# Operands laid out transposed by the host, a quantiser staggered by column group, and last products cut into 328 and 368 columns

**Profile.** The page is one execution under the profiler, slowest core; times in us unless marked ns, Lnnn a source line. Parts: engine busy times, 40 slices in busy tenths (PEclk is TensorE's granted clock), DMA queues, the critical chain, the costliest instruction groups (busy, mean ns, idle before and its releaser), DMA issues.

```text
span 128.0 us, 2115 instructions
## 1 busy us (share of the span) xinstructions
PE 121.6 (95%) x711; PEld 105.3 (82%) x711; DVE 80.9 (63%) x224; ACT 56.1 (44%) x126; POOL 42.0 (33%) x45
## 2 busy tenths in 40 slices
PE   5999999999996899999999999999999999999991
PEld 5997579999995799997999996787777777778780
DVE  0689799996999989999922304383435352546700
ACT  4329916886926998189321202022222122223202
POOL 2055997971289941996800000000000000000000
PEclk9999599999999869999999999999999999999999
DMA  2999561054489950000013000103302121202022
GB/s 42 294 377 362 145 103 22 11 55 68 71 121 401 299 124 0 0 0 5 0 39 65 13 0 5 39 0 116 109 17 95 31 97 26 82 0 82 0 82 82
DMA packets 20174, 11.14 MB, mean 87 GB/s; under 512 B 15453, under 2 KB 15709, under 8 KB 20165
## 3 DMA queue, kind: packets, MB, share of 16 engines
q1 hardware_dynamic: 20164, 11.02, 32.1%
HBM read 7.18 MB, written 2.10 MB: 72 GB/s over the span
## 4 chain that ended last, share of the span: by engine, by line
PE 64%; SPq 15%; DVE 6%; DMA 5%; issue 4%; ACT 3%; POOL 1%; ACTq 0%
PE ps L681 19%; PE ps L844 18%; PE ps L833 10%; PE ps L880 5%; PE ps L857 4%; SPq L270 4%; DMA ids_labeler<-in_itok_B 3%; PE ps L810 3%; SPq L268 3%; SPq L272 3%; SPq L274 3%; PE ps L856 2%; DVE level_sum L570 2%; DVE level_sum L566 2%; DMA a<-in_L_cond_A 2%
## 5 line engine op out<-in xcount | busy, mean ns | idle before, releaser
L844 PE MATMUL ps<-p3c_w_then_r,xt_split 128*128 128x512 f32 (+1 forms) x108 | 26.4, 376 | 0.0
L681 PE MATMUL ps<-qc_split,w_split 128*128 128x344 f32 x144 | 24.8, 335 | 0.7 <-POOL w_split L361 0.6
L681 PEld LDWEIGHTS ps<-qc_split,w_split 128*128 128x128 f32 x144 | 24.2, 200 | 1.1 <-POOL w_split L361 0.9
L844 PEld LDWEIGHTS ps<-p3c_w_then_r,xt_split 128*128 128x128 f32 x108 | 17.8, 189 | 2.5
L404 ACT ACTIVATE ps<-level_sum,step 128x512 f32<-128x512 f32 x24 | 16.1, 690 | 4.5 <-DVE level_sum L566 3.5
L570 DVE SCALAR_TENSOR_TENSOR level_sum<-normalized,thr,ps 128x512 f32<-128x512 f32 x24 | 16.9, 738 | 0.7 <-ACT ps L404 0.3
L681 PE MATMUL ps<-p3c_w_then_r 128*128 128x324 f32 x96 | 14.4, 310 | 0.0
L681 PEld LDWEIGHTS ps<-p3c_w_then_r 128*128 128x128 f32 x96 | 14.3, 188 | 0.0
L833 PE MATMUL ps<-p3c_w_then_r,xt_split 128*128 128x272 f32 x96 | 13.9, 294 | 0.0
L833 PEld LDWEIGHTS ps<-p3c_w_then_r,xt_split 128*128 128x128 f32 x96 | 12.6, 188 | 1.4 <-issue 1.2
L514 DVE TENSOR_TENSOR p3c_w_then_r<-ps,p3c_w_then_r 128x344 fp32r<-128x344 f32 (+2 forms) x18 | 9.2, 541 | 7.2 <-ACT p3c_w_then_r L398 7.1
(11 more groups left out here) (121 smaller groups left out, 186.0 us busy)
## 6 DMA issues: line engine op xcount, KB each, us to landing
w<-in_L_cond_W SPq DMA_DIRECT2D x4, 512.0 KB, 5.2
out_dram<-out_rows SPq DMA_DIRECT2D x7, 256.0 KB, 2.0
w<-in_L_cond_weight SPq DMA_DIRECT2D x2, 512.0 KB, 6.9
x_first_half<-in_x SPq DMA_DIRECT2D x1, 1024.0 KB, 5.7
x_second_half<-in_x SPq DMA_DIRECT2D x1, 1024.0 KB, 10.7
s_hi<-t_split SPq DMA_DIRECT2D x16, 40.5 KB, 2.0
l<-in_L_cond_lora_A SPq DMA_DIRECT2D x8, 64.0 KB, 2.3
s_hi<-t_split SPq DMA_DIRECT2D x6, 81.0 KB, 2.6
```

Source lines behind the costliest of these rows:

```text
L681: mm = pe.matmul(dst, lhs(a), rhs(b), start=(first and n == 0), stop=(last and n == 3 * len(terms) - 1))
L844: pe.matmul(ps[:, bk, 0:e - a], xt[:, u, b, k], pc[:, w, k, a:e], start=(k == 0 and n == 0), stop=False, skip_group_check=True)
```

**Old kernel.**

| | before |
|---|---|
| measured, median of 3 | 129.59 us |
| the profiled execution's own time | 130.08 us |
| its span in the trace | 128.0 us |
| PE busy | 121.6 us (95%), 711 matmuls |
| PE weight loads | 105.3 us (82%) |
| DVE busy | 80.9 us (63%) |
| ACT busy | 56.1 us (44%) |
| POOL busy | 42.0 us (33%) |
| DMA moved | 11.14 MB, mean 87 GB/s |

**Task.**

```python
# layer 0: W0 + LB0 @ LA0 / 2, quantised per group of 128 inputs to 8 levels
lora_delta = lora_B @ lora_A * (LORA_ALPHA / LORA_RANK)
wg = (weight + lora_delta).reshape(O, I // GROUP, GROUP)
normalized = wg / scale
idx = jnp.searchsorted(thresholds, normalized, side='left')
quantized = cb[idx]
w = jax.lax.stop_gradient(quantized - normalized) + normalized
w_eff = (w * scale).reshape(O, I) + lora_delta
x = x + x @ w_eff.T
# layer 1: adapters of rank 16, chosen by id per batch
x = x + einsum('bnr,bor->bno', einsum('bni,bri->bnr', x, B1[id1]), A1[id1])
# layer 2: dense W2 and a labeler of rank 32, chosen by id per batch
x = x + einsum('bsi,oi->bso', x, W2) + einsum('bsr,or->bso', einsum('bsi,bir->bsr', x, L2[id2]), R2) * 0.5
# layer 3: dense W3 and the top 2 of 8 experts of rank 16
logits = einsum('btd,ed->bte', x, Wr) + one_hot(id3) * 5.0
topw, topi = jax.lax.top_k(logits, 2)
gates = jnp.sum(one_hot(topi, E) * softmax(topw)[..., None], axis=-2)
h = einsum('btd,erd->bter', x, A3)
x = x + einsum('bi,oi->bo', x, W3) + 2.0 * einsum('bter,bte,eor->bto', h, gates, B3)
```

**Patch.** The host lays out W3 with Wr and A3, LB0, A1, B1, L2, B3 and x in the orientation that the products need, and packs them in fewer tensors; the kernel loads them and splits them from SBUF, so PE turns nothing but v and the gated h. The eight A1 and the eight B1 loads become eight; the quantiser runs its four groups one after another, overlapped, where it ran two pairs, and POOL makes the first level of groups 1 to 3. The four row blocks stand together, each cut 344, 304 and 384 columns. In the last stage R is kept so that "part a" has 328 columns and "part b" 368 (184 of main, 136 of small and 48 of v, in an order that depends on the parity of the batch), and both corrections run over 128 rows, of which the unused ones are zero.

```diff
+    SV = NC + V
+    CB = 2 * SV
+    CA = QW + V - CB
+    MT = D - CA
+
+    PAIR = NC + 2 * V
+    XW = D + NB // 2 * PAIR
+
+    SW = D + PAIR
+    S_AT = D + V
+
+    RCUT = (0, 344, QW, RW)
...
+        pc, pc_at = sb("p3c_split", [P, 2, KT, QW], F32R)
+        w3 = put("w3c_raw", [P, KT, QW], F32, pc_at + KT * QW * 4)
...
+        xr = put("x_raw", [P, NB, KT, T], F32, xt_at + NB * KT * T * 4)
...
+        USES = ([f"ld{i}" for i in range(KT)] + ["t2a", "t2b"] + [f"qc{i}{h}" for i in range(KT) for h in "ab"]
+                + ["al", "alt", "t1a", "t1b"] + [f"r{g}{c}" for g in range(G) for c in range(3)])
...
+        SETS = ((RING, RING + 1), (after[0], after[1]), (after[4], after[5]))
+        VT_BANK, HGT_BANK = after[2], after[3]
...
+            sp.dma_start(la[:], lora).then_inc(ld_lora, 16)
+            sp.dma_start(cst[:], consts).then_inc(ld_consts, 16)
             for i in range(2):
-                sp.dma_start(w3[:, 2 * i:2 * i + 2], rows(W3)[:, 2 * i:2 * i + 2]).then_inc(ld_w3[i], 16)
...
+            sp.wait_ge(ld_ids, 16)
             for b in range(NB):
-                sp.dma_start(l2[:, :, b, :], L2[bass.ds(labeler[b], 1)].rearrange("e (k p) r -> p (e k) r", p=P))\
-                  .then_inc(ld_l2, 16)
...
+            for i in range(2):
+                h = slice(i * NB // 2, (i + 1) * NB // 2)
+                sp.dma_start(xr[:, h], x[:, h]).then_inc(ld_x[i], 16)
+            sp.dma_start(b3[:], b3_in).then_inc(ld_b3, 16)
...
+            pool.memset(s_hi[:].bitcast(F32), 0.0).then_inc(s_zeroed, 1)
...
+            for t in (t1, t2):
+                for a in (D, S_AT + NC):
+                    pool.memset(t[:, :, a:a + V].bitcast(F32), 0.0).then_inc(t_zeroed, 1)
+            pool.memset(s_lo[:].bitcast(F32), 0.0).then_inc(s_zeroed, 1)
...
+            def normalize(g):
+
                 pool.tensor_tensor(nrm[:, g], w0[:, :, g * P:(g + 1) * P],
-                                   rscale[:, :, g:g + 1].to_broadcast([P, KT, P]), ALU.mult).then_inc(q_n, 1)
-
-            def add_back(g):
+                                   rscale[:, :, g:g + 1].to_broadcast([P, KT, P]), ALU.mult).then_inc(q_n[g], 1)
+                pool.wait_ge(q_n[g], 1)
+                if g >= 2:
+                    pool.wait_ge(q_bias[g - 2], 6)
+                pool.tensor_scalar(acc[:, g % 2], nrm[:, g], thr[:, 6:7], step[:, 6:7], ALU.is_gt, ALU.mult)\
...
+            pool.wait_ge(rs_ready, 1)
+            pool.wait_ge(shifted, KT)
+            normalize(1)
...
+            normalize(2)
+            pool.wait_ge(eye_ld, 2)
+            for g in range(G):
                 finish(g)
-                add_back(g + 1)
+                if g == 0:
+                    normalize(3)
                 w0_low(g)
-                finish(g + 1)
-                w0_low(g + 1)
-
...
+            def add_step(g, s):
+                act.wait_ge(q_sum[g], s + 1)
+                if s == 0 and g >= 2:
+                    act.wait_ge(q_err[g - 2], 1)
+                act.activation(bia[:, g % 2], acc[:, g % 2].rearrange("p k n -> p (k n)"), ACT.Identity,
+                               bias=step[:, 5 - s:6 - s]).then_inc(q_bias[g], 1)
...
+            add_step(0, 0)
+            hi_of("qc0b")
+            add_step(0, 1)
+            hi_of("qc1a")
+            add_step(0, 2)
+            hi_of("qc1b")
+            add_step(0, 3)
+            hi_of("qc2a")
+            add_step(1, 0)
+            ab_high()
+            add_step(1, 1)
+            add_step(0, 4)
+            hi_of("qc2b")
+            add_step(1, 2)
+            add_step(0, 5)
+            hi_of("qc3a")
+            l2_high()
+            add_step(1, 3)
+            hi_of("qc3b")
+            add_step(2, 0)
+            add_step(2, 1)
+            w0_high(0)
+            add_step(1, 4)
+            hi_of("al")
+            hi_of("alt")
+            add_step(2, 2)
+            add_step(1, 5)
+            hi_of("t1a")
+            add_step(2, 3)
+            hi_of("t1b")
+            add_step(3, 0)
+            add_step(3, 1)
+            w0_high(1)
+            add_step(2, 4)
+            hi_of("r00")
+            add_step(3, 2)
+            add_step(2, 5)
+            hi_of("r01")
+            add_step(3, 3)
+            hi_of("r02")
+            add_step(3, 4)
+            hi_of("r10")
+            add_step(3, 5)
+            hi_of("r11")
+            for n in USES[AT["r12"]:]:
                 hi_of(n)
...
+                if n == "r12":
                     w0_high(2)
-                if n == "x7":
-                    w0_high(3)
+                    for b in range(NB):
+                        if b % 4 == 0:
+                            act.wait_ge(ld_x[b // 4], 16)
+                        act.activation(xt[:, HI, b], xr[:, b], ACT.Copy).then_inc(x_hi, 1)
+                        if b == 3:
+                            w0_high(3)
...
+            level(0, 0)
+            lo_of("qc0b")
+            level(0, 1)
+            lo_of("qc1a")
+            level(0, 2)
+            lo_of("qc1b")
+            level(0, 3)
+            lo_of("qc2a")
+            level(1, 1)
+            level(0, 4)
+            lo_of("qc2b")
+            level(1, 2)
+            level(0, 5)
+            lo_of("qc3a")
+            level(1, 3)
+            level(0, 6)
+            lo_of("qc3b")
+            error_of(0)
+            level(2, 1)
+            level(1, 4)
+            lo_of("alt")
+            level(2, 2)
+            level(1, 5)
+            lo_of("t1a")
+            level(2, 3)
+            level(1, 6)
+            lo_of("t1b")
+            error_of(1)
+            level(3, 1)
+            level(2, 4)
+            lo_of("r00")
+            level(3, 2)
+            level(2, 5)
+            lo_of("r01")
+            level(3, 3)
+            level(2, 6)
+            lo_of("r02")
+            error_of(2)
+            level(3, 4)
+            lo_of("r10")
+            level(3, 5)
+            lo_of("r11")
+            level(3, 6)
+            error_of(3)
+
             link(dve.memset(vn[:].bitcast(F32), 0.0))
-
-            dve.wait_ge(ld_lang, 16)
...
-            for k in range(WARM_UPS):
+            for k in range(WARM_UPS + WARM_AGAIN):
                 pe.transpose(ps[:, RING, 0:P], ident[:], ident[:])
-            use("lbt")
...
-            for half in range(2):
-                pe.wait_ge(ld_w3[half], 16)
-                for m in range(KT):
-                    use(f"p3_{m}")
-                    for k in sorted((2 * half, 2 * half + 1), key=lambda k: k == m):
-                        if k == m:
-                            pe.wait_ge(eye3, k + 1)
-                        mm = pe.transpose(bank(f"p3_{m}")[:, k * P:(k + 1) * P], w3[:, k, m * P:(m + 1) * P], ident[:])
-                    if half:
-                        mm.then_inc(filled, 1)
-            pe.wait_ge(ld_wr, 16)
-            pe.wait_ge(ld_a3, 16)
...
-            r_block(0)
-            r_block(1)
-            for b in range(NB):
-                use(f"x{b}")
-                if b % 4 == 0:
-                    pe.wait_ge(ld_x[b // 4], 16)
-                src = (x_a, x_b)[b // 4]
-                for k in range(KT):
-                    mm = pe.transpose(bank(f"x{b}")[:, k * P:(k + 1) * P], src[:, b % 4, k * P:(k + 1) * P], ident[:])
-                mm.then_inc(filled, 1)
-            use("b3t")
-            pe.wait_ge(ld_b3, 16 * KT)
-            for k in range(KT):
-                mm = pe.transpose(bank("b3t")[:, k * P:(k + 1) * P], b3[:, k].rearrange("p e r -> p (e r)"), ident[:])
-            mm.then_inc(filled, 1)
-            r_block(2)
-            r_block(3)
...
+            for g in range(G):
+                r_block(g)
...
-                        mm = pe.matmul(ps[:, SMALL[b % 2], 0:SW], xt[:, u, b, k], small_cols(b, k, w),
-                                       start=(k == 0 and n == 0), stop=(k == KT - 1 and n == 2))
+                        mm = pe.matmul(ps[:, SETS[b % 3][1], 0:CB], xt[:, u, b, k], r_cols(b, k, w),
+                                       start=(k == 0 and n == 0), stop=False, skip_group_check=True)
                 if KT - 1 in ks:
                     mm.then_inc(small_done, 1)
...
-            def main(b, ks):
-                if b >= 3 and 0 in ks:
-                    pe.wait_ge(out_copied, b - 3 + len(main_parts(b)))
-                for bk, a, e in main_parts(b):
-                    for k in ks:
-                        for n, (u, w) in enumerate(PASSES):
-                            pe.matmul(ps[:, bk, 0:e - a], xt[:, u, b, k], pc[:, w, k, a:e],
-                                      start=(k == 0 and n == 0), stop=False, skip_group_check=True)
+            def part_a(b, ks):
+                for k in ks:
+                    for n, (u, w) in enumerate(PASSES):
+                        pe.matmul(ps[:, SETS[b % 3][0], 0:CA], xt[:, u, b, k], r[:, w, k, 0:CA],
+                                  start=(k == 0 and n == 0), stop=False, skip_group_check=True)
...
```

(154 more changed lines are left out.)

686 lines of the change are left out of this document (308 added, 378 removed).

**After the run.** Slower: a run takes 11.4% more time than it did.

The change makes the kernel slower: 144.82 us (median of 4, 143.94 to 145.56) against 129.98 us for the kernel before, a ratio of 1.114 (95% interval 1.105 to 1.122). The profiled execution took 144.79 us, with a span of 143.0 us. PE is busy for 109.5 us (77% of the span), ACT for 57.2, DVE for 81.4 and POOL for 51.0 us.

A forecast was written before the change was run, and what follows sets the result against it. It took PE to bound the kernel, busy 121.6 of 128.0 us. From 129.6 us it took 16.2 us of PE work and added 5.5 us of waits: 118.9 us, between 115.5 and 123.0.

The forecast's parts named there:

- the term for waits: Before and between row blocks: PE waits for the first, third and fourth quantiser groups, 3.5 us allowed.
- to wait for the third group: At the third row block: ACT's high half comes after the second block's last bank, then POOL's subtraction, some 1.3 us.
- its strongest way to the other side: Quantiser groups finish so late that PE waits a dozen us and its clock falls repeatedly: 131 us; slower had chance 0.03.
- The rest of the sum: Apart from waits: 16.2 us of PE work goes, 8.8 by transposes and 7.4 in the last stage.
- The transposes: Before the last stage: 68 PE transposes go, at 0.13 us each, together 8.8 us.
- The last stage: Each batch falls from 6.58 to 5.65 us, 0.93 us less, 7.4 us for eight batches.
- The expert products: In each last-stage batch: 368 and 328 columns take about 0.168 and 0.150 us, without row-change cost.
- a cost of every change in the number of rows: In the last stage: 0.2 us on PE whenever the row count changes, four times per batch.
- At the ends 2 us were allowed: First batch and last gates of the last stage: little PE work covers them, so 2 us of waits return.
- the rivals: Post-measurement explanations, without stated chances: POOL's new first levels; missing transposes or new loads; staggering as such.

The follow-up runs named there:

- POOL's order mended: Previous staggered kernel (128.5 us) with POOL normalising all groups first, DVE making first levels, ACT making L2's high half right behind qc2a: 127.33 us, ratio 0.984.

**Why the prediction was wrong.**

It forecast 118.9 us and a faster kernel; the kernel took 144.82 us against 129.98.

**The main cause** is the order in which the quantiser's new schedule puts work into the queues of ACT, DVE and POOL. Finished groups, and copies and splits that have nothing to do with the quantiser, stand in it behind items that wait for something else, and PE waits for them. With the quantiser and the splits beside it put back into pairs on all three engines, and the rest of the change kept, the kernel took 120.24 us (ratio to the kernel before 0.927, interval 0.920 to 0.934). The new schedule therefore costs 24.6 us (24.2 by the ratios, as the two were measured on different chips), and the rest of the change gives about 9 (129.13 us for the kernel before on the same chip). Of the 24.6 us, 17.5 came back by moving items within and between the queues, with the groups left staggered (127.33 us).

**How it costs.** The profile shows three engines with idle time, ACT 40%, DVE 57% and POOL 36% busy, and PE waiting 24.8 us for them; by these shares none was short of throughput. Each was held by the item at the head of its queue. A level is DVE's comparison of a group with one threshold, a step is ACT's addition behind it, and a split makes the high half of a product's bank on ACT and the low half on DVE. In the first group's stretch of the changed kernel the chain of work that ended last goes (start us, us, what):

```profile
24.39 0.67 DVE level_sum L623
25.08 0.69 ACT ps L389
25.77 0.37 ACT qc_split L382
26.16 0.50 DVE qc_split L553
26.66 0.66 DVE level_sum L623
```

A level is followed by ACT's step, ACT's half of a split, DVE's half of it, and only then the next level: 2.27 us for one level of one group. With the groups in pairs DVE began two levels at 25.83 us and the next two at 27.55, 1.72 us for two. Only one group is in flight in this stretch, and the split of a bank that nobody waits for yet stands between two levels. The Trainium skill says on the page "PSUM — Partial Sum Buffer", section "Engine vs sequencer instructions", that "ScalarE/VectorE/GpSimdE queues are strict FIFO". The traces agree: a copy of 0.36 us whose input was ready at 43.1 us ran at 48.20, behind a split that waited for POOL.

**What each place in the queues was worth.** Items were moved one after another with the groups left staggered. Two copies of the factor al ahead in ACT's queue: 144.8 to 139.8 us. Then the later groups' levels ahead of splits of banks that PE fills late: to 133.3. Then the first group's levels ahead of its splits, and the halves of A1, B1 and L2 earlier: to 128.5. Then POOL's normalising before all, its first levels on DVE, and L2's high half earlier still: to 127.3. The remaining 7 us to the pairs lie mostly at the second group, whose error comes 8.2 us later than in pairs (44.03 us against 35.82). How much of that is the stagger itself and how much is queue order stays open; ACT's copy of the second group, at 50.80 us where POOL had it finished at 48.87, shows that some of it is order.

**The step that failed** is the term for waits: 3.5 us allowed for the first, third and fourth group, 24.8 us measured before the last row block. The two largest waits have no term in it at all: 9.62 us for the low half of L2 and 5.56 us for the copy of al. The first of them was not for the load. The last piece of L2 was issued at 27.1 us and a piece took at most 2.5 us to land, but ACT made its high half at 36.7 us, behind the levels' steps and splits. The prediction did expect PE to wait for the third group, and it did, 6.17 us, but only in small part for the reason given (ACT's copy behind the last bank of the second block, and POOL's 1.3 us): the block ended at 73.2 us and POOL finished the group only at 76.4. The prediction counted every engine's work and did not follow the order in which ACT, DVE and POOL wait for each other: what it took for an overlap was a chain. It did name an outcome of this kind as its strongest way to the other side: a quantiser so late, with POOL carrying first levels and zeroing, that PE waits a dozen us and the kernel takes 131 us, with a chance of 3% for any slowdown. The wait was twice that, the chance was far too small, and POOL's first levels were a tenth of the cause. The rest of the sum nearly held: with the schedule in pairs the kernel took 120.24 us, inside the predicted 115.5 to 123.0.

**The clock made it dearer, but by less than the slower pieces add up to.** After PE's idle time from 30.6 to 40.24 us the granted clock is 0.50, the 1.2 GHz level, and the product for al takes 2.90 us where it took 1.66 in pairs at the full clock; the 24 products behind it take 5.45 instead of 3.84. The second block takes 7.48 us where the first took 5.95, and the last two 13.72 where they took 11.59 before. That is 6.5 us in sum, but two of these pieces ran while something else was late anyway. ACT's queue let the copy of al run only at 48.20 us, and a product that had ended 1.2 us earlier would have changed nothing. And the kernel with fewer rows in the last stage's corrections, which differs only there, kept the full clock in the second block (5.96 us), waited 7.70 us instead of 6.17 behind it, and began the third at 79.14 us instead of 79.34, after a first block that had begun 0.2 us earlier as well. That leaves 1.61 + 2.13 = 3.7 us, of which the kernel before had paid 1.6 on its own first two blocks (13.16 us for what two later ones did in 11.59). By this estimate some 2 us of the loss come by the clock, as a consequence of the waits and no cause of their own.

**The transposes: 8.8 us off PE, right as work, hardly as time.** With the quantiser in pairs the first row block starts at 42.05 us, where it started at 42.75, though Qc begins 3.2 us earlier: what left PE ahead of it became waits, 4.1 us between Qc and the block, of which 2.53 for the low half of L2. The first group was finished at 41.74 us, so without these waits the block could have started only 0.3 us earlier. The last stage begins 3.2 us earlier, at 68.98 instead of 72.17 us. Between the blocks 4.7 us of transposes went, and a wait of 2.14 us came in their place.

**The last stage: right, and a little better per batch.** A batch was forecast at 5.65 us and took 5.44. The products came out as said (2.0 us for twelve of 368 columns, 0.90 for six of 328, 0.33 for a pair of corrections). The expert products were over-sized: the forecast counted six at the full widths, 0.95 us, but part b needs only 184 columns of them, and they took 0.75. The cost of fewer rows was real: with the corrections back over 112 and 48 rows and all else equal, four pieces of each batch grew by 0.19 to 0.22 us and a batch took 6.26 us. The forecast read it as a cost of every change in the number of rows. In fact the weight loader stood idle for 0.16 to 0.22 us only ahead of a load over 48 rows and of the next over 128, and going from 128 to 112 rows cost nothing; a batch has four such places, so the sum was right. The page "TensorE: Matmul & The Clock Gate" of the Trainium skill, section "Step-by-step: what each phase is for", says of the weight load that its timing scales with the column count and that the row count does not matter. For the load itself the trace agrees, 0.18 us over 48 rows and 0.19 over 128; the idle time ahead of it is not covered by that. At the ends 2 us were allowed and 3.2 came (8 x 1.14 = 9.1 us less work, 5.9 us less time): the chain now runs through DVE's gates there, from 98.66 to 101.34 us and from 135.37 to 138.1.

**What the rivals came to.** POOL's first levels are not the main cause: on DVE instead, the staggered kernel takes 142.21 us, 2.6 less. The layout and the loads are not either: with both kept and the schedule in pairs, the kernel takes 120.24 us. That staggering itself costs something is not excluded; it can hold at most the 7 us that were left.

**What to carry to other kernels.**

Where several in-order engines feed one another, write down for each queue what stands directly ahead of an item that another engine waits for, and what that in turn waits for; busy shares say nothing about it, and here 24.6 us hung on the schedule with ACT 40% and DVE 57% busy, and 17.5 of them came back with the groups left staggered. Between two steps of a serial chain put work of a second chain, not the split of a bank that is not yet filled: two levels in 1.72 us against one in 2.27. Judge the parts of a large change one by one: this one held a gain of 9 us and a loss of about 24.

**What the runs showed of the hardware that was not expected.**

In the last stage a matmul over 48 rows cost PE about 0.2 us twice, once ahead of its weight load and once ahead of the next one over 128 rows (0.33 to 0.52 us for a pair of corrections, 0.75 to 0.96 for six expert products behind it); a step from 128 to 112 rows cost nothing. Here zero-filled rows were cheaper than fewer rows. POOL's compare-and-multiply of 128x512 elements took 2.07 us, where DVE took 0.54 to 0.98 for the same in the kernel with POOL's order mended.
